# Diagonal key blocks first in the later half, side work spread by width: one change to an attention and feed-forward block

## The chip, the core and the metric

The kernel runs on one core of a Trainium2 chip. The metric is the device time of one execution in microseconds (us), and lower is better. Five engines work side by side from their own queues and meet at semaphores: TensorE (PE; its weight loads are shown apart as PEld), VectorE (DVE), ScalarE (ACT), GpSimd (POOL) and SyncE (SP), which here issues the transfers.

## What is computed

The input x is one sequence of 4096 rows of 256. The block adds to x a layer norm of causal attention over 16 heads of 16, and to that a layer norm of a gated feed-forward net with ternary weights. The change lies in the attention alone:

```python
def split_heads(t, d):
    return t.reshape(B, S, N_HEADS, d).transpose(0, 2, 1, 3)
q = split_heads(x @ w_q + b_q, D_K)
k = split_heads(x @ w_k + b_k, D_K)
v = split_heads(x @ w_v + b_v, D_V)
scores = jnp.einsum('bhsd,bhtd->bhst', q, k) * scale
causal = jnp.triu(jnp.ones((S, S), dtype=bool), k=1)
scores = jnp.where(causal, -jnp.inf, scores)
attn = jax.nn.softmax(scores, axis=-1)
out = jnp.einsum('bhst,bhtd->bhsd', attn, v)
```

## The kernel before, in words

The program has three stages: `project` makes q, k and v; `attend` runs the 16 heads one after the other; `feed_forward` does the rest. Only `attend` is touched, and the order that it plans ahead.

**Tiles and quads.** The 4096 queries are eight row tiles j of 512, the keys 32 blocks kb of 128. A tile of weights is one key block against one row tile: 128 keys on the partitions, 512 queries along them. On the diagonal (kb at or above 4j) the queries ahead of the key block are left out, so the four diagonal blocks of a row tile have 512, 384, 256 and 128 columns (`first_column`, line 342). A head has 144 tiles, taken four at a time in 36 quads g. Each of the four columns c of a quad carries one row tile of the later half (j = 7 - c) through its key blocks in rising order, and then the row tile j = c of the earlier half (`tile_of`, line 336). The later half's diagonal blocks so fall at quads 16 to 31, one column at a time; all of the earlier half's fall at quads 32 to 35.

**A tile's way.** TensorE makes the product of k and q (`product`, line 800, issued at line 807), and adds minus the row maximum with a second matmul into the same bank (`minus_max`, line 810, issued at line 816). ScalarE takes the exponential (line 645). On a diagonal tile GpSimd clears the 128 columns that straddle the diagonal (line 612). Then TensorE multiplies with the values (`values`, line 761, issued at line 776), four tiles of a quad at once, each into its own 32 partitions of one bank; the values of quad g - 1 stand behind the scores of quad g in TensorE's queue. Four banks hold scores, twelve buffers the exponentials. ScalarE copies a finished row tile out (line 628).

**Side work.** The row maxima must be known ahead of the scores, so they come from a separate pass: `max_units` (line 367) lists units of up to 512 columns, 35 for the earlier half of the rows and 98 for the later. TensorE makes a unit's scores (`side`, line 742, issued at line 751) into one of three banks, using the half of the array's rows that the product next to it leaves free; VectorE reduces the bank (lines 669 and 674). After the last unit of a half `finish_max` (line 653) closes it, a "turn" (line 758) transposes the result on TensorE, VectorE casts it (line 685), and SyncE spreads it over the rows that `minus_max` reads (line 529).

**The plan.** `side_plan` (line 398) gives each unit of a head a position, 0 to 143, four to a quad, position i belonging to tile i of that quad. In the order of a head come the units of its own earlier half that are left (29; the first `HEAD_START` = 6 were made in the head before), the 98 units of the next head's later half, whose first 34 read only upper halves of q and k (`upper`, line 393), and 6 units of the next head's earlier half. Before the change they take one position each up to 126 and six of the last seventeen. The first unit of the next head's later half stands at position 29, its last at 126, the turns at 36 and 134. A second list, `FIRST_UNITS` (line 424), runs ahead of head 0.

**Stacks.** q and k of a head lie in stacks, loaded by SyncE in halves of the sequence (`load_stack`, line 551; the pieces at line 92, then a copy into the other partitions at line 103). The upper half for the head after next is issued at the end of a head, behind the row loads and the store of the later half. TensorE waits for it at the first unit of a following head (line 796). SyncE's program is one queue: the row loads (line 524) are held until VectorE has cast the turn.

Of the kernel before, what the change touches and what calls it, by code (L numbers as in the profile page):

```python
# [9 lines left out]

# [1 line left out]

# [18 lines left out]
TOK = 512  # L33
NT = S // TOK
CB = TOK // P
# [50 lines left out]
def tile_kept(t):  # L86

    return (t % 2, TILE_STORES * (t // 2 + 1 + ST_CR))
# [244 lines left out]
NQ = CB * (NT + 1)  # L333


def tile_of(g, c):

    later = CB * (NT - c)
    return (0, NT - 1 - c, g) if g < later else (1, c, g - later)


def first_column(j, kb):

    return max(0, kb * P - j * TOK)


def on_diagonal(j, kb):
    return kb * P >= j * TOK


TILES = CB * NQ
# [5 lines left out]
ORDER = (0, 2, 1, 3)  # L357

MASKED = [sum(on_diagonal(*tile_of(n, c)[1:]) for n in range(g + 1) for c in range(CB)) for g in range(NQ)]
PSUM_SCORES, N_SCORES = 0, 4  # L360
PSUM_SIDE, N_SIDE = 4, 3
# [5 lines left out]
def max_units(half):  # L367

    tiles = list(reversed(range(NT // 2, NT) if half == 0 else range(NT // 2)))
    units = []
    for a in tiles:
        t0 = a * TOK
        for r in range(CB):
            units += [[(a * CB + r, t * TOK, TOK, 0)] for t in range(a + (r == CB - 1))]
        units.append([(a * CB + 2, t0, 3 * P, 0), (a * CB, t0, P, 3 * P)])
        if half == 1 and a in tiles[2:]:
            units.append([(a * CB + 1, t0, 2 * P, 0)])  # L380
        elif a % 2 == 0:
            units.append([(b * CB + 1, b * TOK, 2 * P, n * 2 * P) for n, b in enumerate((a, a + 1))])
    return units


def half_of(unit):
    return 0 if unit[2][0][0] >= NB // 2 else 1


HEAD_START = 6  # L390


def upper(unit):

    return all(sb_ >= NB // 2 and t0 >= S // 2 for sb_, t0, _, _ in unit)


def side_plan():

    low = max_units(1)  # L400
    high = sorted(max_units(0), key=lambda unit: not upper(unit))
    row = ([("max", 0, u) for u in low[HEAD_START:]] + [("max", 1, u) for u in high]
           + [("max", 1, u) for u in low[:HEAD_START]])
    full = CB * (NQ - CB) - 1
    plan = [(n if n < full else full + (n - full) * (TILES - full) // (len(row) - full), 0, unit)
            for n, unit in enumerate(row)]
    done = [max(at for at, _, u in plan if u[1] == ahead and half_of(u) == half) for ahead, half in ((0, 1), (1, 0))]
    plan.append((done[0] + 2 * CB, 1, ("turn", 0, 1)))
    plan.append((done[1] + 2 * CB, 1, ("turn", 1, 0)))
    plan.sort(key=lambda x: x[:2])  # L410
    return plan


def last_tile(unit):

    return max(piece[0] for piece in unit) // CB


SIDE = side_plan()
NU = len(SIDE)  # L420
assert TILES % N_PROBS == 0 and TILES % N_SCORES == 0


FIRST_UNITS = ([("max", 0, u) for u in max_units(1)[:HEAD_START // 2]]
               + [("max", 0, u) for u in sorted(max_units(0), key=last_tile)]
               + [("turn", 0, 0)] + [("max", 0, u) for u in max_units(1)[HEAD_START // 2:HEAD_START]])
N_EARLY = sum(unit[0] == "max" and last_tile(unit[2]) < NT - 1 for unit in FIRST_UNITS[:-1 - HEAD_START // 2])
N_FIRST = len(FIRST_UNITS)
CHAIN = 2

# [23 lines left out]
def heads_written_out(head):  # L454

    for h in range(H):
        head(h, h % 2)
# [13 lines left out]
def attend(nc, io, qk_d, v_all, attn_d, den_d, raw_d, weights, consts, front, exact, ident, causal, stacks,  # L471
# [6 lines left out]
    with ExitStack() as ctx:  # L478
# [27 lines left out]
        def wait(eng, s, value):  # L506

            if not isinstance(value, int) or value > 0:
                eng.wait_ge(s, value)
# [9 lines left out]
        with nc.Block() as block:  # L519

            @block.sync
            def _(sp):
                def load_rows(half, index):
                    hold(sp, side_used, index + 1, passed)
                    for part in range(2):
                        for pair in range(2):
                            group = 1 - pair if half == 0 else pair
                            at = part * (NB // 2) + pair * 2 * CB
                            sp.dma_start(row_max[group * HP + part:group * HP + part + 1,
                                                 half * 2:half * 2 + 2].bitcast(F32),  # L530
                                         neg_rows[at:at + 2 * CB, half].bitcast(F32)).then_inc(rows_loaded, 16)
# [57 lines left out]
                sp.wait_ge(constants, 4)  # L589
                load_rows(0, FIRST_UNITS.index(("turn", 0, 0)))  # L590
                heads_written_out(head)
# [7 lines left out]
            @block.gpsimd  # L599
            def _(pool):  # L600
                def head(h, u):
                    for g in range(NQ):
                        for i, c in enumerate(ORDER):
                            _, j, kb = tile_of(g, c)
                            if not on_diagonal(j, kb):
                                continue
                            n = g * CB + i
                            hold(pool, probs_made, h * TILES + (n + 1), passed)

                            c0 = first_column(j, kb)  # L610
                            cols = probs[:, n % N_PROBS, c0:c0 + P]
                            nc.gpsimd.affine_select(out=cols, in_=cols, compare_op=ALU.is_ge, fill=0.0, base=0,  # L612
                                                    pattern=[[1, P]], channel_multiplier=-1).then_inc(masked, 1)

                chain = Chain(pool, constants, 0)
                chain.link(pool.memset(row_max[:].bitcast(F32), 0.0))
                chain.link(pool.memset(ones[:].bitcast(F32), 0.0))
                for group in range(2):
                    chain.link(pool.memset(ones[group * HP:group * HP + 2].bitcast(F32), 1.0))
                heads_written_out(head)  # L620
# [31 lines left out]
            def _(dve):  # L652
# [75 lines left out]
                left = [len(max_units(0))]  # L728
                for n, unit in enumerate(FIRST_UNITS):
                    mine = left if unit[0] == "max" and half_of(unit) == 0 else None  # L730
# [10 lines left out]
            def _(pe):  # L741
# [19 lines left out]
                def values(h, u, g):  # L761

                    if g == 0:
                        if h == 0:
                            pe.wait_ge(v_done, NT * CB // 2 + CB // 2)
                        wait(pe, out_copied, h * COPIES)
                    for c in range(CB):
                        if g == CB * (NT - c):
                            pe.wait_ge(out_copied, h * COPIES + (CB - c))
                    pe.wait_ge(probs_made, h * TILES + (g + 1) * CB)  # L770
                    if any(on_diagonal(*tile_of(g, c)[1:]) for c in range(CB)):
                        pe.wait_ge(masked, h * DIAGONALS + MASKED[g])
                    for i, c in enumerate(ORDER):
                        _, j, kb = tile_of(g, c)
                        c0 = first_column(j, kb)
                        mm = nc.tensor.matmul(ps[c * Q4:(c + 1) * Q4, PSUM_OUT, c0:TOK],  # L776
                                              v_all[:, h * HV + kb * VW:h * HV + kb * VW + Q4], probs[:, (g * CB + i) % N_PROBS, c0:TOK],
                                              start=(kb == 0), stop=(kb == (j + 1) * CB - 1), skip_group_check=True)
                    mm.then_inc(values_made, 1)

                def head(h, u):
# [5 lines left out]
                    def sides(at, group):  # L787

                        while due and due[0][1][0] == at:
                            m, (_, _, unit) = due.pop(0)  # L790
                            if not unit_kept(unit, h):
                                continue
                            if unit[0] == "max" and unit[1] == 1:
                                for lower in range(1 if upper(unit[2]) else 2):
                                    if lower not in seen:
                                        pe.wait_ge(stack_loaded[lower], (h + 1) * 16 * LOADS)
                                        seen.add(lower)
                            side(unit, group, h, side_index(h, m))
# [49 lines left out]
                for t in (NT - 3, NT - 2):  # L848
                    odd, count = tile_kept(t)
                    pe.wait_ge(qk_stored[odd], count)  # L850
                for n, unit in enumerate(FIRST_UNITS):
                    if n == N_EARLY:
                        odd, count = tile_kept(NT - 1)
# [533 lines left out]
```

## Time and profile before

| | |
|---|---|
| median of 3 runs | 2424.07 us (2423.51 to 2425.12) |
| the profiled execution | 2423.58 us |
| its span, first to last instruction | 2421.6 us |
| mean granted clock of TensorE | 0.979 |
| busy: TensorE, VectorE, ScalarE, GpSimd | 2370.3, 1902.8, 1417.9, 159.1 us |
| heads 0 to 15, by first product | 180.75 us to about 1717 us |

Times of the trace are microseconds from the start of the span. Busy time of an engine is the union of its instructions; TensorE's matmuls are pipelined and their ends are modelled, so that the starts of successive quads tell more of it than its busy share. The clock is given as the share that was granted, of 2.4 GHz: 1.00, or 0.50 for 1.2 GHz.

### The profile page before, as it was taken

The page shows a single profiled execution, that of the slowest core. Times are in us where ns is not written, and L with a number is a line of the kernel's source. Part 1 is how long each engine was busy: PE and PEld are TensorE (multiplying, and loading weights), DVE is VectorE, ACT ScalarE, POOL GpSimd, SP SyncE. Part 2 cuts the span into 40 slices and gives each one's busy share as a digit, 9 for nine tenths or more (in the row PEclk, how much of TensorE's full clock was granted, in tenths as well). Part 3 has the DMA queues.
Part 4 walks back from the last instruction along what each step waited for, and adds up shares of the span by engine and source line. Part 5 has one row for each costly group of instructions (what it writes and reads, how often), then busy time and mean ns, then how long its engine had stood idle before and what let it go on. Part 6 is the DMA issues. An engine that isn't in the chain of part 4 may idle for free. (4 is left out here: it accounts for less than half of the span.)

```text
span 2421.6 us, 41960 instructions
## 1 busy us (share of the span) xinstructions
PE 2370.3 (98%) x15170; PEld 1377.2 (57%) x15170; DVE 1902.8 (79%) x4321; ACT 1417.9 (59%) x2776; POOL 159.1 (7%) x538
## 2 busy tenths in 40 slices
PE   8899999999999999999999999999799999999998
PEld 5544444444444444444444444444488888888887
DVE  6699898898898988988989889886556557556653
ACT  2207777777777777777777777778523333333341
POOL 1000100101101001001010010010100000000000
PEclk9859999999999999999999999999899999999999
DMA  5767314124043141240330422402110011001000
GB/s 187 233 209 196 56 21 76 27 50 76 4 73 56 22 76 32 45 76 9 68 65 12 76 37 40 76 19 76 40 27 10 26 36 36 9 27 35 10 1 18
DMA packets 52461, 137.19 MB, mean 57 GB/s; under 512 B 13296, under 2 KB 28144, under 8 KB 43632
## 3 DMA queue, kind: packets, MB, share of 16 engines
q1 hardware_dynamic: 52256, 134.52, 24.3%
q8 instruction: 121, 1.98, 0.4%
q14 instruction: 84, 0.69, 0.1%
HBM read 72.86 MB, written 36.96 MB: 45 GB/s over the span
## 5 line engine op out<-in xcount | busy, mean ns | idle before, releaser
L669 DVE TENSOR_REDUCE a_part_max<-ps 128x1 f32<-128x512 f32 (+3 forms) x2176 | 1273.2, 636 | 143.9 <-PE ps L751 136.8
L645 ACT ACTIVATE a_probs<-ps 128x512 f32<-128x512 f32 (+3 forms) x2304 | 1113.0, 568 | 450.6 <-PE ps L816 447.9
L751 PE MATMUL ps<-k_stack,q_stack 64*128 64x512 f32 (+3 forms) x2304 | 882.5, 438 | 10.1 <-DMA qk_parts<-p_hi 7.3
L816 PE MATMUL ps<-a_row_max,a_ones 33*128 33x512 f32 (+3 forms) x2304 | 758.3, 401 | 0.0
L807 PE MATMUL ps<-q_stack,k_stack 64*128 64x512 f32 (+3 forms) x2304 | 744.0, 406 | 3.5 <-DMA a_row_max<-a_neg_rows 3.5
L807 PEld LDWEIGHTS ps<-q_stack,k_stack 64*128 64x128 f32 x2304 | 372.4, 186 | 481.6 <-ACT a_probs L645 442.8
L776 PE MATMUL ps<-a_probs,v_all 128*32 128x512 f32 (+2 forms) x4608 | 592.8, 569 | 0.2
L751 PEld LDWEIGHTS ps<-k_stack,q_stack 64*128 64x128 f32 x2304 | 421.1, 190 | 214.0 <-DVE a_part_max L669 150.1
L816 PEld LDWEIGHTS ps<-a_row_max,a_ones 33*128 33x128 f32 x2304 | 408.8, 185 | 20.2 <-issue 6.2
L1207 PE MATMUL ps<-q_stack,ffn_h 128*128 128x512 f32 x1024 | 400.7, 391 | 0.0
L1207 PE MATMUL ps<-k_stack,ffn_h 128*128 128x512 f32 x1024 | 398.7, 389 | 0.0
L612 POOL TENSOR_SCALAR_AFFINE_SELECT a_probs<-a_probs 128x128 f32<-128x128 f32 x512 | 147.3, 293 | 1455.4 <-ACT a_probs L645 1451.4
L1207 PEld LDWEIGHTS ps<-q_stack,ffn_h 128*128 128x128 f32 x1024 | 192.3, 188 | 40.0
L1207 PEld LDWEIGHTS ps<-k_stack,ffn_h 128*128 128x128 f32 x1024 | 192.2, 188 | 39.9
L1027 ACT ACTIVATE f_ring<-ps,ffn_h_s 128x512 f32<-128x512 f32 x128 | 85.0, 687 | 216.0 <-PE ps L1207 206.9
L1117 DVE CAST q_stack<-f_ring 128x512 fp32r<-128x512 f32 x128 | 54.3, 424 | 161.3 <-ACT f_ring L1027 161.3
L776 PEld LDWEIGHTS ps<-a_probs,v_all 128*32 128x32 f32 x4608 | 90.9, 108 | 138.7 <-ACT a_probs L645 90.2
L674 DVE CUSTOM_DVE_ANT_0 ps<-ps,causal 128x128 f32<-128x128 f32 x512 | 142.7, 300 | 0.0
L1148 DVE SCALAR_TENSOR_TENSOR f_ring<-ps,ffn_w_s,f_ring 128x512 f32<-128x512 f32 x64 | 47.5, 750 | 90.4 <-ACT f_ring L1047 53.1
L1207 PE MATMUL ps<-f_xh,ffn_w 128*128 128x512 f32 x256 | 102.2, 399 | 2.1 <-DVE f_xl L1113 2.1
L1207 PE MATMUL ps<-f_xl,ffn_w 128*128 128x512 f32 x256 | 101.9, 398 | 0.0
L1118 DVE TENSOR_TENSOR k_stack<-f_ring,q_stack 128x512 fp32r<-128x512 f32 x128 | 88.6, 692 | 4.4
(84 smaller groups left out, 1246.1 us busy)
## 6 DMA issues: line engine op xcount, KB each, us to landing
k_stack<-qk_parts SPq DMA_DIRECT2D x120, 128.0 KB, 4.8
q_stack<-qk_parts SPq DMA_DIRECT2D x120, 128.0 KB, 6.1
q_stack<-q_stack SPq DMA_DIRECT2D x30, 512.0 KB, 4.2
k_stack<-k_stack SPq DMA_DIRECT2D x30, 512.0 KB, 6.6
qk_parts<-p_hi SPq DMA_DIRECT2D x8, 1024.0 KB, 4.5
qk_parts<-p_lo SPq DMA_DIRECT2D x8, 1024.0 KB, 7.5
ffn_h<-raw_h SPq DMA_DIRECT2D x2, 4096.0 KB, 14.3
p_xin<-in_x SPq DMA_DIRECT2D x8, 512.0 KB, 8.7
```

Source lines behind the costliest of these rows:

```text
L612: nc.gpsimd.affine_select(out=cols, in_=cols, compare_op=ALU.is_ge, fill=0.0, base=0, pattern=[[1, P]], channel_multiplier=-1).then_inc(ma ...
L645: nc.scalar.activation(probs[:, n % N_PROBS, c0:TOK], ps[:, PSUM_SCORES + n % N_SCORES, c0:TOK], ACT.Exp, scale=SCALE).then_inc(probs_made, 1)
L669: last = nc.vector.tensor_reduce(part_max[:, sb_, t0 // TOK:t0 // TOK + 1], ps[:, bank, col:col + w - on], AX.X, ALU.max)
L674: last = nc.vector.tensor_tensor_reduce(out=block_, in0=block_, in1=causal[:], scale=1.0, scalar=LOWEST, op0=ALU.add, op1=ALU.max, accum_o ...
L751: mm = nc.tensor.matmul(ps[:, bank, col:col + w], q_st[rows, sb_ * P:(sb_ + 1) * P], k_st[rows, t0:t0 + w], start=True, stop=True)
L776: mm = nc.tensor.matmul(ps[c * Q4:(c + 1) * Q4, PSUM_OUT, c0:TOK], v_all[:, h * HV + kb * VW:h * HV + kb * VW + Q4], probs[:, (g * CB + i) ...
L807: nc.tensor.matmul(ps[:, PSUM_SCORES + n % N_SCORES, c0:TOK], k_st[rows, kb * P:(kb + 1) * P], q_st[rows, j * TOK + c0:(j + 1) * TOK], sta ...
L816: nc.tensor.matmul(ps[:, PSUM_SCORES + n % N_SCORES, c0:TOK], ones[low], row_max[low, half * 2 + j % 2, c0:TOK], start=False, stop=True).t ...
L1027: nc.scalar.activation(ring[:, (FB + n) % N_RING], ps[:, BF + m % NF], ACT.Gelu, scale=scales[:, m:m + 1]).then_inc(gelu_done, 1)
L1117: chain.link(nc.vector.tensor_copy(dst_h, src))
L1118: nc.vector.tensor_tensor(dst_l, src, dst_h.bitcast(F32), ALU.subtract).then_inc(split_done, 1)
L1207: mm = nc.tensor.matmul(ps[:, bank], as_(w[:, k, m * P:(m + 1) * P]), as_(part[:, k]), start=(k == 0 and part is hi), stop=(k == w[:].shap ...
```

## The change

The key blocks of a later row tile are taken in a turned order: its last four, the diagonal ones, come first, then the rest from 0 on. So quads 0 to 3 are 512, 384, 256 and 128 columns wide in all four columns, quads 4 to 31 are 512 wide throughout, and quads 32 to 35 stay as they were. Since key block 0 no longer opens a row tile's sum, the flags that open and close it now come from the quad. `HEAD_START` goes from 6 to 12, with three of these twelve still ahead of the later half in the list that runs before head 0 and nine behind its turn. And the plan places units by the width of the quads: each position counts 256 columns plus the width of its quad, and the 133 units are spread evenly over that sum. By this plan the quads hold 4, 4, 2, 2, then 4 each (5 in quad 8, 3 in quads 12 and 23), and 4, 4, 3 and 1 in quads 32 to 35, turns among them. The first unit of the next head's later half stands at position 27, its last at 126, the turns at 34 and 134; position 134 also holds a unit, ahead of the turn.

```diff
 def tile_of(g, c):
     later = CB * (NT - c)
-    return (0, NT - 1 - c, g) if g < later else (1, c, g - later)
+    if g >= later:
+        return 1, c, g - later
+    return 0, NT - 1 - c, (g - CB) % later
+
+
+def opens(g, c):
+    return g == 0 or g == CB * (NT - c)
+
+
+def closes(g, c):
+    return g == NQ - 1 or g == CB * (NT - c) - 1
...
-HEAD_START = 6
+HEAD_START = 12
+FIRST_LOW = 3
...
+QUAD_FIXED = 256
+
+
+def bisect_of(ends, at):
+    return next(n for n, end in enumerate(ends) if at < end)
...
-    full = CB * (NQ - CB) - 1
-    plan = [(n if n < full else full + (n - full) * (TILES - full) // (len(row) - full), 0, unit)
-            for n, unit in enumerate(row)]
+    widths = [max(TOK - first_column(*tile_of(g, c)[1:]) for c in range(CB)) for g in range(NQ)]
+    ends = list(itertools.accumulate(QUAD_FIXED + w for w in widths for _ in range(CB)))
+    plan = [(bisect_of(ends, (n * ends[-1]) // len(row)), 0, unit) for n, unit in enumerate(row)]
...
-FIRST_UNITS = ([("max", 0, u) for u in max_units(1)[:HEAD_START // 2]]
+FIRST_UNITS = ([("max", 0, u) for u in max_units(1)[:FIRST_LOW]]
                + [("max", 0, u) for u in sorted(max_units(0), key=last_tile)]
-               + [("turn", 0, 0)] + [("max", 0, u) for u in max_units(1)[HEAD_START // 2:HEAD_START]])
+               + [("turn", 0, 0)] + [("max", 0, u) for u in max_units(1)[FIRST_LOW:HEAD_START]])
...
-                                              start=(kb == 0), stop=(kb == (j + 1) * CB - 1), skip_group_check=True)
+                                              start=opens(g, c), stop=closes(g, c), skip_group_check=True)
```

## Rows read from the trace of the kernel before

**Rows 1.** The page, busy time by engine, and the masks' group of its instructions.

```profile
PE 2370.3 (98%) x15170; PEld 1377.2 (57%) x15170; DVE 1902.8 (79%) x4321; ACT 1417.9 (59%) x2776; POOL 159.1 (7%) x538
...
L612 POOL TENSOR_SCALAR_AFFINE_SELECT a_probs<-a_probs 128x128 f32<-128x128 f32 x512 | 147.3, 293 | 1455.4 <-ACT a_probs L645 1451.4
```

**Rows 2.** Order of time, TensorE, quads 32 to 35: start, us, instruction.

```profile
848.85 0.50 PE L807 MATMUL ps<-q_stack,k_stack 64*128 64x512 f32 x2
...
851.21 0.44 PE L807 MATMUL ps<-q_stack,k_stack 64*128 64x384 f32 x1
...
853.92 0.39 PE L807 MATMUL ps<-q_stack,k_stack 64*128 64x256 f32 x2
...
855.62 0.33 PE L807 MATMUL ps<-q_stack,k_stack 64*128 64x128 f32 x2
...
857.01 0.50 PE L807 MATMUL ps<-q_stack,k_stack 64*128 64x512 f32 x1
```

**Rows 3.** Order of time, TensorE, head 7 from quad 0 to quad 9.

```profile
858.72 0.42 PE L776 MATMUL ps<-a_probs,v_all 128*32 128x128 f32 x8
859.08 0.50 PE L807 MATMUL ps<-q_stack,k_stack 64*128 64x512 f32 x1
...
861.11 1.07 PE L776 MATMUL ps<-a_probs,v_all 128*32 128x512 f32 x8
862.11 0.49 PE L807 MATMUL ps<-q_stack,k_stack 64*128 64x512 f32 x1
...
876.11 0.49 PE L807 MATMUL ps<-q_stack,k_stack 64*128 64x512 f32 x1
...
876.68 0.51 PE L751 MATMUL ps<-k_stack,q_stack 64*128 64x512 f32 x2
...
881.95 0.50 PE L807 MATMUL ps<-q_stack,k_stack 64*128 64x512 f32 x1
```

**Rows 4.** Order of time, TensorE, values of quads: middle of head 6; last head.

```profile
818.04 1.06 PE L776 MATMUL ps<-a_probs,v_all 128*32 128x512 f32 x8
...
828.88 1.07 PE L776 MATMUL ps<-a_probs,v_all 128*32 128x512 f32 x8
...
1656.86 1.06 PE L776 MATMUL ps<-a_probs,v_all 128*32 128x512 f32 x8
...
1661.45 1.06 PE L776 MATMUL ps<-a_probs,v_all 128*32 128x512 f32 x8
```

**Rows 5.** Order of time, VectorE: casts of heads 6 and 13, start of head 7.

```profile
852.43 0.28 DVE L685 CAST a_neg_rows<-ps 32x128 fp32r<-32x128 f32 x1
...
857.55 4.14 DVE L669 TENSOR_REDUCE a_part_max<-ps 128x1 f32<-128x512 f32 x7 [0.48 <-PE ps L751]
...
1527.85 0.28 DVE L685 CAST a_neg_rows<-ps 32x128 fp32r<-32x128 f32 x1
```

**Rows 6.** Order of time, SyncE: stack copies issued in heads 7 and 14.

```profile
868.55 0.59 SPq L103 DMA_DIRECT2D k_stack<-k_stack  x1
...
1544.40 0.59 SPq L103 DMA_DIRECT2D k_stack<-k_stack  x1
```

**Rows 7.** Line 103 in heads 7 and 14: these two copies' time to landing.

```profile
DMA to landing us min/median/max: 4.2/5.4/6.6
...
DMA to landing us min/median/max: 4.2/6.3/8.3
```

**Rows 8.** Stretches: length, busy by engine, granted clock, transfers' share and rate.

```profile
180.70:185.10 4.40, 4.35 (x20) 3.90 (x22) 3.38 (x6) 2.73 (x6) 0.00 (x0) 0.50 1.11 162
...
1717.80:1721.10 3.30, 0.00 (x0) 0.00 (x0) 1.45 (x3) 1.88 (x2) 0.00 (x0) 1.00 0.26 71
1721.30:1730.20 8.90, 0.00 (x0) 0.00 (x0) 7.86 (x29) 0.41 (x2) 0.00 (x0) 0.50 0.42 131
```

**Rows 9.** Order of time, TensorE, head 0: first product, first values.

```profile
180.75 0.76 PE L807 MATMUL ps<-q_stack,k_stack 64*128 64x512 f32 x1 [2.97 <-DMA a_row_max<-a_neg_rows]
...
185.73 1.06 PE L776 MATMUL ps<-a_probs,v_all 128*32 128x512 f32 x8
```

More of the change, by code:

```diff
@@ L13 @@
+import itertools
 from contextlib import ExitStack
@@ L421 @@
 assert TILES % N_PROBS == 0 and TILES % N_SCORES == 0
-FIRST_UNITS = ([("max", 0, u) for u in max_units(1)[:HEAD_START // 2]]
+FIRST_UNITS = ([("max", 0, u) for u in max_units(1)[:FIRST_LOW]]
                + [("max", 0, u) for u in sorted(max_units(0), key=last_tile)]
-               + [("turn", 0, 0)] + [("max", 0, u) for u in max_units(1)[HEAD_START // 2:HEAD_START]])
-N_EARLY = sum(unit[0] == "max" and last_tile(unit[2]) < NT - 1 for unit in FIRST_UNITS[:-1 - HEAD_START // 2])
+               + [("turn", 0, 0)] + [("max", 0, u) for u in max_units(1)[FIRST_LOW:HEAD_START]])
+N_EARLY = sum(unit[0] == "max" and last_tile(unit[2]) < NT - 1 for unit in FIRST_UNITS[:FIRST_UNITS.index(("turn", 0, 0))])
 N_FIRST = len(FIRST_UNITS)
```

## The prediction

> **What bounds the kernel now.** I read the page first [rows 1]: TensorE is busy throughout, but its ends are modelled, so that share proves little. The next view is the order of time on TensorE in one interior head, where the quads can be timed by the first product of each. In the middle of a head four quads take 10.84 us, 2.71 each; in the last head, where no maxima of a following head are made, two quads take 4.59, so 2.30 each [rows 4]. Four side units therefore cost 0.41 us a quad, 0.10 each, and the rest is TensorE's own. Quads 17 to 19 have one tile of 384, 256 or 128 columns among three of 512, and they still take 2.71: 818.04 to 828.88 is such a stretch. A narrow tile runs beside a side unit of 512 columns in the other half of the rows, and its values beside three values of 512. So half the narrow tiles save nothing today. Where all four tiles are narrow they do save: quads 32 to 35 take 2.36, 2.71, 1.70 and 1.39 [rows 2].
>
> Two other limits stand close behind. VectorE takes 0.60 us a full unit when its bank is ready: seven in a row last 4.14, the last being a shorter one of 0.55 [rows 5]; quads 0 and 1 run at that pace. And there is a transfer: the upper half of the next head's q and k stacks. SyncE issues it behind the row loads, and those follow the cast of the turned maxima near the end of the head before. In head 7 that cast starts at 852.43 [rows 5], the last copy of the stack is issued at 868.55 [rows 6] and lands 6.6 us later, 875.15 [rows 7]. The first unit that reads it, at position 29, runs at 876.68 [rows 3]. The slack is 1.5 us of a head of 96.5 (852.43 to 1527.85 is seven heads [rows 5]). In head 14 the same chain lands 24.9 us after its cast instead of 22.7 [rows 5 to 7], later than position 29 would want it. **The head is already within a microsecond or two of waiting for this transfer.**
>
> **The change, part by part.** Work per head is the same: 144 tiles, 133 units, 32 masks. What moves is their place.
>
> *Quads 0 to 6.* Quads 0 to 3 become 512, 384, 256 and 128 wide. The four value products of 512 take 1.00 (861.11 to 862.11), of 128 take 0.36 (858.72 to 859.08) [rows 3]; 384 and 256 I put at 0.78 and 0.57 on the line between. Less these, quads 34 and 35 leave 0.92 and 0.82 for scores with one unit each [rows 2]. By the new plan the quads hold 4, 4, 2, 2, 4, 4 and 4 positions with a unit. Quad 0 stays at 2.07 (857.01 to 859.08). Quad 1 is paced by VectorE, whose first two units are now a diagonal and a mixed one, so 3.03 becomes 3.2. Quad 2 is 0.92 + 0.1 + 0.78 = 1.85 with rounding, quad 3 is 0.82 + 0.1 + 0.57 = 1.5, quad 4 is 2.71 less 0.64 for values of 128, with a little lag 2.15. Quads 5 and 6 carry the units with most diagonals, 3.0 and 2.7. Sum 16.5, against 19.10 now (857.01 to 876.11) [rows 3]: **2.6 us less**. The masks of quads 0 to 3 add a wait ahead of their values; GpSimd needs 0.29 each [rows 1], 1.2 a quad, and the values come a whole score stage after the exponentials, so I cost this at nothing, and at 0.3 a quad should the cover fail.
>
> *The first unit of the next head.* Only 23 maxima of a head's own are left in it, so the first one ahead stands at position 27 instead of 29, in a shorter run-up: about 1.5 before the end of quad 6, 15.0 us after the head's first product instead of 19.7. It waits for the stack. TensorE runs in order, so behind that wait are the second half of the score, the values of quad 5 and all of quad 7; ScalarE and VectorE run dry.
>
> *Quads 32 to 35.* They take 4, 4, 3 and 1 side entries instead of 1, 3, 1 and 1. The half's last maximum still stands at 126, and its closing chain on VectorE frees no bank for some 0.7 us; in quads 7 and 8, which hold that chain and four units each, the two take 5.84 (876.11 to 881.95) [rows 3] instead of 5.42, so +0.4. Quad 32: 2.71 + 0.4 = 3.1, which is 0.75 more. Quad 33 gets units at 133 and 134 ahead of the turn, both at the pace of VectorE: its cast starts 2.15 after the quad's first product instead of 1.22 (851.21 to 852.43 [rows 2, 5]), 0.95 later. Quads 33 and 34 grow by about 0.2 each. So the head's end falls some 4.2 behind the cast; now it is 4.58. The row loads after the cast are part of either figure, and I let them bound it from 4.1 to 4.6.
>
> *When the stack lands.* The chain from cast to landing is SyncE's and the transfers' own: 22.7 in head 7 and 24.9 in head 14 [rows 5 to 7]; the 14 chains lie between 22.5 and 24.9, with a mean of 23.4. The change touches none of its steps. After the change it lands 23.4 - 4.2 = 19.2 after the head's first product, for a unit ready at 15.0: **TensorE waits about 4.2 us a head**, 14 heads long. Bounds are 2.5 and 6.
>
> *The new cycle.* With such a wait the head is a loop: cast, 23.4 to the landing, then the work to the next cast. Now that work is 948.92 - 876.68 = 72.24 (the cast of head 7 one head after 852.43). It grows by the way from position 27 to 29 (rest of quad 6 1.42, then 0.57 into quad 7, 1.99), by 0.75 in quad 32 and 0.95 up to the cast; it shrinks by 0.48, the closing chain that now passes inside the wait, and by 0.2, two positions left empty. That is 75.25. The loop is 98.65 against 96.49: **+2.16 a head, 30.2 over 14**.
>
> *The clock.* TensorE idle for 4 us has a second price. Between 1717.80 and 1721.10 it ran nothing at full clock, and from 1721.30 the granted clock was 0.50 [rows 8]. At the start of head 0 it was 0.50 for 4.4 us of dense work [rows 8], and the score stages of quads 0 and 1 took 4.98 (180.75 to 185.73 [rows 9]) against 1.71 + 2.03 in head 7 [rows 3]: 1.2 us lost, part of it hidden behind VectorE. After the wait VectorE has no backlog, so less hides; all of 4.4 us at half speed would be 2.2. I take 1.7 for each wait, **24 over 14**, bounds 0 and 35. The Trainium skill's page "TensorE: Matmul & The Clock Gate", section "HAM oscillation — how this bites in real kernels", tells of a loop whose waits for transfers send each next burst of matmuls back to the lower clock; by that rule every head pays. The trace agrees as far as it goes, with its 0.50 after 1721.
>
> *The ends.* The six more units ahead of head 0 run while its row loads are under way, for 0.3 to 0.9. Head 0 has its stack asked for at its very start and keeps its gain; the last head makes no units ahead and waits for nothing, and loses part of its gain because its quads 16 to 31 have no units for narrow tiles to hide behind today. Together, with the shorter hand-over, -1.4, bounds -4 and +2.
>
> **The sum.** The profiled execution took 2423.58, 2.0 more than its span, and the median is 0.5 above it. 30.2 + 23.8 - 1.4 = 52.6 more; on the median 2476.7, say 2476.
>
> **The rivals.**
> First, the clock holds, or falls after few of the waits: 2424 + 30.2 - 1.4 = 2453. For it: 4 us is not much longer than the 3.3 after which the idle clock was still full [rows 8]. Against it: the lower clock followed that very idle stretch.
> Second, on the other side: the run-up is not exposed and the head keeps what its front gains. Per head that is -2.6 for the front, -0.2 for two empty positions, +1.5 for the tail, -1.3; over 15 heads -19, so 2405. It decides at one point: the chain from cast to landing would have to be at most 4.2 + 15.0 = 19.2 us. The shortest of the 14 is 22.5, and nothing in the change shortens it.
> Third, the waits come but half as long, because quads 0 to 6 don't shrink as I think, VectorE being the pace; then the loop is still 98.65, since what the front loses the wait loses too, but the clock is less often let down: 2453 to 2465. The loop depends on tail and transfers alone.
> Fourth, the clock also drops in the eight narrow quads or stays low longer: 1 us a head more, 2490 and above. In today's narrow quads it stays at full.
>
> **How the numbers follow.** Forecast with the clock falling, 2476: 0.50. Waits at full clock or in between: 0.27. Worse: 0.08. Front gain kept, 2405: 0.09. Something cancelling near nothing: 0.06. The range takes in the first two with the bounds of the chain (0.7 us a head either way, 10 us): 2440 to 2492. A measurement of this kernel can tell about 0.2%, 4.85 us; faster 0.09, same 0.05, slower 0.86.
>
> **What would show it.** Right: TensorE's weight load of line 751's group waits for the stack copy about 4 us in each of 14 heads, 50 to 65 us in total; it happens in quad 6; casts stand 98 to 101 us apart; quads 2 and 3 take 1.9 and 1.5; the granted clock has a dip after each wait. Wrong: casts closer than 96.5 us, or no wait for the stack at all; or a wait with an even clock (first rival). If the values of quads 0 to 3 wait for GpSimd, my zero for the masks was wrong.

## The result, and the profile after

The changed kernel takes 2487.53 us (median of 6 runs, 2485.29 to 2490.20) against 2424.99 for the kernel before (6 runs beside it): ratio 1.0259, 95% interval 1.0247 to 1.0270, 62.5 us slower. The profiled execution took 2485.29 with a span of 2483.3; the mean granted clock fell from 0.979 to 0.965. The forecast was 2476 with a range of 2440 to 2492.

All new line numbers are 20 higher than before: side units L771, casts L705, products L827. The page first: busy time by engine, and the masks' group.

```profile
PE 2383.9 (96%) x15170; PEld 1380.7 (56%) x15170; DVE 1906.3 (77%) x4321; ACT 1427.3 (57%) x2776; POOL 155.8 (6%) x538
...
L632 POOL TENSOR_SCALAR_AFFINE_SELECT a_probs<-a_probs 128x128 f32<-128x128 f32 x512 | 144.0, 292 | 1520.7 <-ACT a_probs L665 1513.2
```

The work is the same as in [rows 1], to the instruction. What is new shows in the waits (us in total, times, longest). After:

```profile
PEld ps L771 <- DMA k_stack<-k_stack: 53.4, 14, 5.2
PE ps L771 <- DMA k_stack<-k_stack: 47.3, 14, 4.8
```

Before:

```profile
PEld ps L751 <- DMA k_stack<-k_stack: 1.5, 3, 0.9
PE ps L751 <- DMA k_stack<-k_stack: 0.5, 1, 0.5
```

One wait for the stack copy in each of 14 heads. Next the order of time on TensorE around the start of head 7 (start, us, instruction; idle time before it and its releaser in brackets): the narrow tail, then head 7 up to quad 7.

```profile
874.68 0.50 PE L827 MATMUL ps<-q_stack,k_stack 64*128 64x512 f32 x1
...
877.95 0.44 PE L827 MATMUL ps<-q_stack,k_stack 64*128 64x384 f32 x2
...
881.00 0.38 PE L827 MATMUL ps<-q_stack,k_stack 64*128 64x256 f32 x1
...
882.93 0.33 PE L827 MATMUL ps<-q_stack,k_stack 64*128 64x128 f32 x2
...
884.32 0.49 PE L827 MATMUL ps<-q_stack,k_stack 64*128 64x512 f32 x1
...
889.69 0.39 PE L827 MATMUL ps<-q_stack,k_stack 64*128 64x256 f32 x2
...
891.39 0.32 PE L827 MATMUL ps<-q_stack,k_stack 64*128 64x128 f32 x1
...
893.07 0.49 PE L827 MATMUL ps<-q_stack,k_stack 64*128 64x512 f32 x1
...
899.32 0.39 PE L827 MATMUL ps<-q_stack,k_stack 64*128 64x512 f32 x1
...
902.29 0.79 PE L771 MATMUL ps<-k_stack,q_stack 64*128 64x512 f32 x1 [2.40 <-DMA k_stack<-k_stack]
...
903.01 1.93 PE L796 MATMUL ps<-a_probs,v_all 128*32 128x512 f32 x8
904.88 0.79 PE L827 MATMUL ps<-q_stack,k_stack 64*128 64x512 f32 x1
```

Quads 32 to 35 take 3.27, 3.05, 1.93 and 1.39, against 2.36, 2.71, 1.70 and 1.39 in [rows 2]. Quads 2 and 3 of head 7 take 1.70 (889.69 to 891.39) and 1.68. The product of position 27 runs at 899.32, 15.00 after the head's first. The unit that belongs to it waits until 902.29, and then a matmul of 512 columns takes 0.79 instead of 0.49, and eight values 1.93 instead of 1.06 [rows 4]. The reason stands in the stretches of that time (length, busy by engine, granted clock, transfers' share and rate):

```profile
884.32:899.30 14.98, 14.85 (x133) 8.20 (x131) 13.70 (x47) 10.49 (x27) 5.10 (x19) 1.00 0.71 123
...
902.30:909.10 6.80, 6.80 (x30) 2.48 (x30) 3.35 (x5) 2.77 (x5) 0.00 (x0) 0.52 0.83 115
909.10:916.00 6.90, 6.82 (x53) 3.32 (x51) 5.50 (x12) 4.24 (x8) 0.00 (x0) 1.00 0.78 157
```

Around the end of the wait the granted clock falls to 0.50, that is 1.2 GHz, from 901.95 to 908.77 (the stretch of 6.80 shows 0.52 because it reaches 0.3 us past that), and 30 matmuls take the time of 53. Each of the 14 waits has such a dip at its end: in six heads it is 3.41 us long and begins 0.2 to 0.7 after the landing, in eight it is 6.83 long and begins 0.2 to 2.5 ahead of it. The kernel before has none between 185 us, in head 0, and the end of the heads.

Three more views: the casts on VectorE give the cycle of a head, SyncE's order of time shows when the stack copy is issued, and the list of transfers issued between 893 and 903 us (count, KB each, us from issue to landing) how long it takes.

```profile
880.04 0.27 DVE L705 CAST a_neg_rows<-ps 32x128 fp32r<-32x128 f32 x1
...
980.84 0.27 DVE L705 CAST a_neg_rows<-ps 32x128 fp32r<-32x128 f32 x1
```

```profile
895.65 0.59 SPq L104 DMA_DIRECT2D k_stack<-k_stack  x1
```

```profile
k_stack<-k_stack SPq DMA_DIRECT2D x1, 512.0 KB, 6.6
```

The copy lands at 895.65 + 6.6 = 902.2, 22.2 after the cast, and the next cast follows 78.6 later. The same reading over heads 1 to 14, as means:

| us | before | after |
|---|---|---|
| cast to first product of the head | 4.63 | 4.27 |
| cast to landing of the stack | 23.36 | 23.17 |
| first product to the product of the first unit's position | 19.33 | 15.00 |
| landing to next cast | 73.14 | 77.91 |
| cycle, cast to cast | 96.50 | 101.08 |

4.58 more a head, times 14 heads, is 64 us. The ends give back the rest, the last head above all: from its first product to the end of its last values 86.63 instead of 88.71.

### The profile page after: what moved, and what is told of

It reads as the page before. It is cut to its first block and busy times, and to the rows that moved or that the text cites. A ratio compares the mean times of both kernels' runs of the same rounds, so it can differ in the third digit from the quotient of the medians.

```text
span 2483.3 us, 41800 instructions
## 1 busy us (share of the span) xinstructions
PE 2383.9 (96%) x15170; PEld 1380.7 (56%) x15170; DVE 1906.3 (77%) x4321; ACT 1427.3 (57%) x2776; POOL 155.8 (6%) x538
## 5 line engine op out<-in xcount | busy, mean ns | idle before, releaser
L771 PE MATMUL ps<-k_stack,q_stack 64*128 64x512 f32 (+3 forms) x2304 | 892.9, 444 | 60.4 <-DMA k_stack<-k_stack 47.3
L827 PE MATMUL ps<-q_stack,k_stack 64*128 64x512 f32 (+3 forms) x2304 | 756.0, 412 | 0.0
L827 PEld LDWEIGHTS ps<-q_stack,k_stack 64*128 64x128 f32 x2304 | 375.3, 189 | 473.0 <-ACT a_probs L665 408.7
L796 PE MATMUL ps<-a_probs,v_all 128*32 128x512 f32 (+3 forms) x4608 | 587.0, 582 | 0.0
L771 PEld LDWEIGHTS ps<-k_stack,q_stack 64*128 64x128 f32 x2304 | 424.2, 194 | 267.3 <-DVE a_part_max L689 135.5
L796 PEld LDWEIGHTS ps<-a_probs,v_all 128*32 128x32 f32 x4608 | 91.7, 109 | 144.1 <-ACT a_probs L665 95.7
```

Source lines behind the costliest of these rows:

```text
L771: mm = nc.tensor.matmul(ps[:, bank, col:col + w], q_st[rows, sb_ * P:(sb_ + 1) * P], k_st[rows, t0:t0 + w], start=True, stop=True)
L827: nc.tensor.matmul(ps[:, PSUM_SCORES + n % N_SCORES, c0:TOK], k_st[rows, kb * P:(kb + 1) * P], q_st[rows, j * TOK + c0:(j + 1) * TOK], sta ...
```

## The experiments

Two questions. Is it the wait for the stack, with its clock dip, that costs the 62 us, or something else that the change brought (narrow quads, masks, denser units)? And what would the change be worth without it? Each kernel was timed beside the kernel before, at 2423.6 to 2424.8 us; ratios are to that time. Cycles and landings are means over heads 1 to 14.

### The parts alone

The new order of key blocks with the old plan and `HEAD_START` 6:

```diff
-HEAD_START = 12
+HEAD_START = 6
...
-    widths = [max(TOK - first_column(*tile_of(g, c)[1:]) for c in range(CB)) for g in range(NQ)]
-    ends = list(itertools.accumulate(QUAD_FIXED + w for w in widths for _ in range(CB)))
-    plan = [(bisect_of(ends, (n * ends[-1]) // len(row)), 0, unit) for n, unit in enumerate(row)]
+    full = CB * (NQ - CB) - 1
+    plan = [(n if n < full else full + (n - full) * (TILES - full) // (len(row) - full), 0, unit)
+            for n, unit in enumerate(row)]
```

> Only the order of key blocks is changed; the plan and its head start of six units are those of before. Theory: quads 0 to 3 hold four units each and run at VectorE's 0.6 us a unit, so the run-up to position 29 shrinks by no more than a microsecond and the stack is waited for by 0 to 1 us; the tail is that of before. 2408 to 2424. Rival (the order itself makes the loss, by waits for masks or short quads): 2440 or more.

Measured: 2417.53 (2414.99 to 2420.24), ratio 0.9976 (0.9966 to 0.9986). And the old order with the new plan and `HEAD_START` 12:

```diff
-    if g >= later:
-        return 1, c, g - later
-    return 0, NT - 1 - c, (g - CB) % later
+    return (0, NT - 1 - c, g) if g < later else (1, c, g - later)
```

> Only the plan is changed (head start of twelve, units spread by width); the key blocks keep the order of before. Theory: the first unit of the next head stands at position 24, about 16 us after the head's first product, the stack lands at about 19, so TensorE waits some 3 us and the clock dips in most heads; quads 32 to 35 are as full as in the changed kernel. A head of 99.5 to 101.5, 2470 to 2497. Rival (the plan is harmless by itself): 2415 to 2430.

Measured: 2477.56 (2469.88 to 2488.48), ratio 1.0235 (1.0211 to 1.0259). So the order by itself gains and the plan loses by itself. Waits and two stretches of the plan's kernel, before and behind a wait in head 6:

```profile
PEld ps L769 <- DMA k_stack<-k_stack: 28.9, 14, 2.8
PE ps L769 <- DMA k_stack<-k_stack: 24.5, 14, 2.5
```

```profile
796.00:801.00 5.00, 3.26 (x28) 1.69 (x25) 3.32 (x19) 2.40 (x5) 0.00 (x0) 1.00 1.02 216
801.10:804.50 3.40, 3.40 (x19) 1.69 (x17) 2.57 (x4) 2.28 (x4) 0.00 (x0) 0.51 1.03 145
```

With the old order the front of a head is longer, so the first unit (here at position 24) comes 16.3 us after the head's first product instead of 15.0, and the waits are half as long. The loop barely changes: 23.1 from cast to landing, and then 75.9 to the next cast in the seven heads without a dip. The profiled execution has dips in the other seven, and there the same way takes 77.1 to 77.4 with a dip of 3.41 us and 78.4 with one of 6.83. **That is the price of a dip within one kernel: 1.4 and 2.5 us.** The 2.5 rests on one head here; in the changed kernel, against the same 75.9, the six dips of 3.41 give 1.4 as well and the eight of 6.83 a mean of 2.5. Without a dip the loop is 23.1 + 75.9 = 99.0 here, and 101.08 less a mean dip of 2.0 = 99.1 in the changed kernel: what the narrow front saves, the wait takes back.

### The wait taken away, the change kept

`load_stack` is cut in two: the pieces of the next upper half (`first_of_stack`) are issued ahead of the row loads, their copies (`rest_of_stack`) right behind the rows, and the store comes last:

```diff
                         hold(sp, scores_made, h * TILES + LATER, passed)
+                        if h < H - 2:
+                            first_of_stack(h + 2, 1)
                         load_rows(0, side_index(h, following))
-                        store(h, 0, range(CB), CB)
                         if h < H - 2:
-                            load_stack(h + 2, 1)
+                            rest_of_stack(h + 2, 1)
+                        store(h, 0, range(CB), CB)
```

> The changed kernel, but SyncE issues the eight first pieces of the next upper stack half ahead of the row loads, and the copies into the other partitions right behind them, ahead of the store. Theory (the loss is TensorE's wait for that stack and the low clock after it): the stack lands some 10 us earlier, the wait of about 4 us in quad 6 and the clock's dip vanish in all 14 heads, a head falls from 101.1 us to 96.1 (the length of head 0, which has no wait, less its slower first quads), plus up to 0.7 where the rows now queue behind the pieces: 2412 to 2428 us. Rival (the loss sits in the narrow quads and in the fuller tail, and the wait only takes up time that would be lost anyway): 2465 or more.

Measured: 2419.94 (2418.49 to 2422.36), ratio 0.9986 (0.9976 to 0.9995). The stack lands 10.9 after the cast, no wait for it is left, no dip, clock 0.979, and the cycle is 96.34. A smaller step, the stack ahead of the store only:

```diff
                         load_rows(0, side_index(h, following))
-                        store(h, 0, range(CB), CB)
                         if h < H - 2:
                             load_stack(h + 2, 1)
+                        store(h, 0, range(CB), CB)
```

> The changed kernel with one step of SyncE's order turned round: the next upper stack half is loaded behind the row loads but ahead of the store of the later half, whose eight transfers took 2.8 us of the queue. Theory (the wait follows the landing of the stack one to one): the landing comes 2.8 us sooner after the cast, the wait falls from about 3.8 us to about 1, a cycle from 101.1 to 97.0 to 98.3 us, the lower end where the clock no longer dips (1.2 to 1.4 us a dip by the two runs before): 2430 to 2450. Rival (the wait is set by something else in the queue, such as the sharing of the transfer engines): under half of that, 2460 or more.

Measured: 2419.51 (2418.53 to 2422.03), ratio 0.9983 (0.9973 to 0.9992): 68 us less than the changed kernel (67 when each is taken against the kernel before beside it), from one swap in SyncE's program. That is below the expected 2430 to 2450. Its waits:

```profile
PEld ps L771 <- DMA k_stack<-k_stack: 15.3, 15, 1.6
...
PE ps L771 <- DMA k_stack<-k_stack: 5.5, 10, 0.9
```

The landing came 2.75 earlier (20.42 after the cast), as expected. The gain was larger than expected: the lower end had no dip either, but priced the dip at 1.2 to 1.4, and it was 2.0, as the sum below shows. A wait of about 1 us is left, and landing to cast is 75.90, the same as in the undisturbed heads of the plan's kernel. 20.42 + 75.90 is the cycle of 96.32. The changed kernel has 23.17 + 77.91: of the 4.76 between them the transfer is 2.75 and the dip 2.01.

### The wait kept, the clock held

17 useless matmuls of 128 rows and 512 columns into the bank of the first unit, issued ahead of TensorE's wait:

```diff
+                                        if lower == 0 and h > 0:
+                                            keep_busy(side_index(h, m))
                                         pe.wait_ge(stack_loaded[lower], (h + 1) * 16 * LOADS)
...
+                    def keep_busy(index):
+                        wait(pe, side_used, index - (N_SIDE - 1))
+                        for _ in range(FILL):
+                            nc.tensor.matmul(ps[:, side_bank(index), 0:TOK], q_st[:, 0:P], k_st[:, 0:TOK],
+                                             start=True, stop=True)
```

> The changed kernel with 17 matmuls of 128 x 512 of no use, about 3.7 us at full clock, put ahead of the wait for the stack in heads 1 to 14, into the side bank that the next unit overwrites. Theory (the low clock after the wait costs 1.2 to 2.2 us a head): the granted clock stays at 1.00 through the heads and the time falls by 17 to 30 us, to 2457 to 2470. Rival (the dip costs nothing, since other engines pace the quads behind the wait): 2484 to 2492.

Measured: 2469.60 (2468.32 to 2470.28), ratio 1.0186 (1.0169 to 1.0203), 17.9 less than the changed kernel by doing more. Order of time on TensorE in head 7, and the stretch over the same place:

```profile
893.66 4.16 PE L827 MATMUL ps<-k_stack,q_stack 128*128 128x512 f32 x17
897.74 0.50 PE L772 MATMUL ps<-k_stack,q_stack 64*128 64x512 f32 x1
...
898.17 1.06 PE L797 MATMUL ps<-a_probs,v_all 128*32 128x512 f32 x8
```

```profile
899.10:906.00 6.90, 6.82 (x54) 3.23 (x52) 5.42 (x10) 4.24 (x8) 0.00 (x0) 1.00 0.62 93
```

The clock holds at 1.00, values take 1.06 again, and landing to cast is 76.61. That is 0.7 above the 75.90 of the last kernel, because the filling reaches past the landing: in 12 of 14 heads the first unit starts 0.6 to 1.2 us behind it. Counted from the start of that unit, the way to the next cast is 75.80 here, 75.86 in the last kernel and 77.87 in the changed one: with the wait kept and the clock held, the 2.0 of the dip are gone. The times agree less sharply. 14 times 0.7 is 10; with the 17.9 (16.5 when each kernel is taken against the kernel before beside it) that is 26 to 28 for 14 dips, 1.9 to 2.0 each. Without dips and filling, the wait alone would leave about 2460, an estimate: 2469.6 less 10.

### A better version, and two misses

The new order and old plan, with the pieces issued early:

```diff
-HEAD_START = 12
+HEAD_START = 6
... (the old plan, and SyncE's order as in the early version above)
```

> The new order of key blocks with the plan of before, and the next upper stack half asked for ahead of the row loads. Theory: the order alone already starts the first unit ahead 18.8 us after the head's first product, where the stack lands, so only the few heads that waited gain: 0 to 6 us less than the order alone, less what the row loads lose behind the pieces, 2412 to 2420. Rival (the transfer order helps by itself, wait or no wait): 2405 or less.

Measured: 2449.18 (2447.34 to 2451.59), ratio 1.0103 (1.0086 to 1.0120): a miss, 29 us above the upper end. Its waits, and TensorE ahead of head 7:

```profile
PEld ps L842 <- DMA a_row_max<-a_neg_rows: 28.4, 15, 3.2
PE ps L842 <- DMA a_row_max<-a_neg_rows: 24.2, 15, 3.0
```

```profile
866.35 0.64 PE L811 MATMUL ps<-a_probs,v_all 128*32 128x256 f32 x8
868.33 0.50 PE L842 MATMUL ps<-q_stack,k_stack 64*128 64x512 f32 x1 [1.33 <-DMA a_row_max<-a_neg_rows]
```

Now the rows are late: from cast to first product 6.17 instead of 4.6, and in seven heads the clock falls around that wait too. SyncE's queue in this kernel, and then in the early version of the changed kernel, at the same place (start, us, instruction):

```profile
860.77 1.81 SPq L93 DMA_DIRECT2D q_stack<-qk_parts  x4
862.71 2.65 SPq L553 DMA_DIRECT2D a_row_max<-a_neg_rows  x4
```

```profile
848.45 1.82 SPq L93 DMA_DIRECT2D q_stack<-qk_parts  x4
852.18 2.65 SPq L553 DMA_DIRECT2D a_row_max<-a_neg_rows  x4
```

With the changed kernel's fuller tail the last piece is issued 1.9 us before the first row load; with the old thin tail the cast comes earlier and the rows follow the pieces 0.1 us behind. From the first row load's issue to the head's first product it is 5.6 us here (862.71 to 868.33) and 3.9 there (852.18 to 856.10). That the small row loads stand in line behind 128 KB pieces fits these times. The Trainium skill's page "DMA: Bandwidth & Descriptors", section "Queues, rings and completion order", has a transfer's semaphore step land only after every earlier write of the same transfer engine. The two times fit that; a run that varies that gap alone was not made, so the cause stays argued.

The changed kernel with the early pieces, and units that touch the diagonal spread one to a quad instead of a run of them:

```diff
-    row = ([("max", 0, u) for u in low[HEAD_START:]] + [("max", 1, u) for u in high]
-           + [("max", 1, u) for u in low[:HEAD_START]])
+    own = [("max", 0, u) for u in low[HEAD_START:]]
+    ahead = [("max", 1, u) for u in high]
+    heavy = [u for u in own + ahead if diagonal(u[2])]
+    full = [u for u in ahead if not diagonal(u[2])]
+    row = [u for u in own if not diagonal(u[2])]
+    while heavy or full:
+        row += heavy[:1] + full[:3]
+        heavy, full = heavy[1:], full[3:]
+    row += [("max", 1, u) for u in low[:HEAD_START]]
```

> The changed kernel with the stack asked for early, and the units that touch the diagonal spread one to a quad over quads 4 to 24 instead of standing in bursts in quads 0, 3 to 7 and 9 to 15. Theory (what the narrow quads gain is given back in quads where VectorE has two or more such units, 2.93 to 3.31 us instead of 2.71): these quads come to 2.71 to 2.8, a head from 96.3 to 93.8 to 94.8, less one wait of some 6 us in head 0, whose stack lands later: 2390 to 2405. Rival (these quads are long for another cause, the turn or the copies out): 2415 or more.

Measured: 2427.43 (2426.04 to 2430.88), ratio 1.0014 (1.0004 to 1.0024): the second miss. Quads 4 to 24 now hold one such unit each, and eight of them still took 2.84 to 3.56, so runs of such units are not what makes all of the long quads long. Quads 4 to 15 took 0.7 less together than in the early version, but quad 16, where the turn now stands, took 3.56 instead of 2.72, and the cycle stayed at 96.35. What makes the other seven long was not run by itself. The 7.5 us above the early version are lost in head 0, which took 105.8 instead of 96.7: the first unit of head 1 now stood at position 17 and waited for its stack, and the clock was at 0.50 for 13.65 us from 191.97 on:

```profile
PEld ps L798 <- DMA k_stack<-k_stack: 6.4, 1, 6.4
PE ps L798 <- DMA k_stack<-k_stack: 6.0, 1, 6.0
```

The traces show where the front's gain goes, and it is for the most part not in quads 4 to 24 (us, means over heads 1 to 14):

| quads | before | new order, old plan | early version |
|---|---|---|---|
| 0 to 6 | 19.10 | 18.55 | 17.01 |
| 7 to 9 | 9.06 | 9.11 | 9.24 |
| 10 to 15 | 16.76 | 16.76 | 16.96 |
| 16 to 31 | 43.38 | 43.44 | 43.32 |
| 32 to 35 | 8.20 | 8.16 | 9.81 |

Under the new plan quads 2 and 3 hold two entries each instead of four, and quads 32 to 35 twelve together instead of six. The front gains 2.09, and the tail gives 1.61 of it back; the old plan with the new order gains only 0.55 but pays nothing in the tail. A plan with the thin front and the old tail was not run.

Last, the swap of stack and store, with the new order and the old plan, and with the kernel before:

```diff
                         load_rows(0, side_index(h, following))
-                        store(h, 0, range(CB), CB)
                         if h < H - 2:
                             load_stack(h + 2, 1)
+                        store(h, 0, range(CB), CB)
```

> The new order of key blocks with the old plan (as in e3_order_only), and SyncE loads the next head's upper-half stack after the rows but ahead of the store, as in e5_before_store. In e3 the upper half landed 23.2 us after the cast and 18.6 us after the head's first product, just when the first unit that reads it came up (18.8), which left some 5 us of short waits in all. Theory (the transfer only has to be in before the first unit; nothing of the tail pays for a store that goes a little later): landing 20.4 us after the cast, no waits for the stack, cycle 95.9 to 96.0 us, no dip of the clock, 2411 to 2417 us. Rival (the store that now waits behind the stack holds back a buffer that VectorE needs, or the rows queue as in e6): cycle 96.5 or more, 2424 us or more.

> The kernel before with that one swap alone: the next head's upper-half stack after the rows but ahead of the store. The kernel before waited some 2 us in all for the stack. Theory (earlier landing is worth what the wait was, and nothing where there was no wait): 2421 to 2426 us, no difference that can be told. Rival (the swap helps by itself, so that what e5_before_store won was not the wait): 2415 us or less, a cycle of 96.0 us or less.

Measured: 2416.72 (2415.32 to 2418.79), ratio 0.9968 (0.9956 to 0.9980), and 2424.40 (2423.69 to 2426.51), ratio 0.9999 (0.9990 to 1.0008). The short waits that the new order alone still had,

```profile
PEld ps L771 <- DMA k_stack<-k_stack: 3.0, 3, 1.2
PE ps L771 <- DMA k_stack<-k_stack: 1.7, 3, 0.8
```

are gone, and the casts of the faster kernel stand 95.94 apart:

```profile
848.90 0.28 DVE L705 CAST a_neg_rows<-ps 32x128 fp32r<-32x128 f32 x1
...
944.84 0.28 DVE L705 CAST a_neg_rows<-ps 32x128 fp32r<-32x128 f32 x1
```

In both kernels the landing comes 3.0 earlier. In the kernel before that buys nothing (cycle 96.47 against 96.50): only three heads waited, 1.5 us in all. The new order with the old plan is faster than both kernels, by 0.32% with the swap and 0.24% without; the two intervals overlap.

## Why the prediction was right, and where its sizes were off

**The bound** was read rightly. The transfer of the upper half stack had 1.5 us of slack [rows 3, 6, 7], and a plan that moved its first reader forward by 4.3 us ran into it. The wait is in quad 6, in 14 heads, 53.4 us in total (50 to 65 forecast), 3.9 a head from position 27 to the landing (4.2 forecast).

**The front.** Position 27 stands at 15.00, as put, and in part by luck: quads 0 to 5 take 14.1 instead of 13.8, and the position comes 0.9 into quad 6 instead of 1.2. Quads 0 to 6, in the early version that doesn't wait, take 17.0 instead of 16.5: quads 0, 3, 4 and 6 are 0.14 to 0.24 longer than put, and only quad 2 is much shorter (1.69; its terms add up to 1.80, not the 1.85 given). So quads 2 and 3, forecast at 1.9 and 1.5, came out alike. Casts stand 101.08 apart in the mean, just above the forecast 98 to 101. The masks cost nothing, as assumed: in the changed kernel no wait of the values is put down to GpSimd, and those for ScalarE's weights total 95.7 us against 90.2.

**The chain** was 23.17 for 23.4, the hand-over 4.27 for 4.2. The working of the latter (0.95 later for the cast, 0.2 each for quads 33 and 34) gives 4.0; the quads grew by 0.34 and 0.23, the cast by 0.87.

**The new cycle is the step that was mis-sized**: "That is 75.25" for landing to cast. Without a dip it measured 75.90. Against the working there, in the swapped version, quads 7 to 9 gave back 0.26 instead of 0.48, since only quad 9 became shorter while quads 7 and 8, now with the turn, grew; quads 10 to 31 grew by 0.13 (10 to 15 by 0.21), where the prediction took off 0.2 for two empty positions; quad 32 grew by 0.92 and not 0.75. **The clock** is the second: 1.7 for each wait, measured 2.0. It went by a stretch of 4.4 us at 0.50, and the 14 dips were 5.4 long in the mean. Together 0.65 + 0.3 - 0.2 (the chain) = 0.7 a head, 10 us over 14, which is the distance from the forecast's rise of 52.6 to the measured 62.5.

**The rivals.** The first, a clock that holds, is out: 14 dips at 14 waits. Its time of 2453 would have been about 2460, estimated from the filled kernel. The Trainium skill's page "TensorE: Matmul & The Clock Gate", section "HAM oscillation — how this bites in real kernels", has every wait of such a loop followed by the lower clock. Here that was so in 14 of 14 heads, at 2.9 to 5.3 us from the first unit's position to the landing, but in the plan's kernel, at 1.3 to 2.9 us, in only seven of 14. The second named the right switch (chain against run-up), and the swap threw it, but its price was too hopeful: 2405 was expected of a kept front gain and 2419.5 came, since the cycle without a wait is 96.3 and not 95.2. The front gains 2.1 and not 2.6, and the rest of the head gives nearly all of it back, quads 32 to 35 above all. The third did not occur in the changed kernel; the plan's kernel shows it: shorter waits, same loop, fewer dips. The fourth did not occur: the clock is full in the narrow quads.

## What to carry to other kernels

When a plan moves work forward, look up for each moved reader when its data land; a transfer with 1.5 us of slack is a wall, and behind it any gain turns into waiting. A wait of TensorE costs more than its length when the clock falls behind it: here 2.75 us of later landing cost 4.76 a head. Before giving up such a change, look at what stands ahead of the transfer in its queue: one store moved behind it was worth 68 us here, and nothing in the kernel that did not wait.

## What the runs showed of the hardware that was not expected

Around the waits of the changed and the plan's kernel the dips of the clock came in two lengths, 3.41 and 6.83 us, and cost 1.4 and 2.5 us of a head. Work at half speed all through them would lose half of their length, 1.7 and 3.4, if none of it were hidden. In the plan's kernel waits of nearly the same length had a dip in some heads and none in others, and its four runs spread over 19 us (2469.88 to 2488.48) where the other changed kernels spread over 2 to 5; that the number of dips differs from run to run would explain it. The mean granted clock of these runs points that way, from 0.974 in the fastest to 0.967 in the slowest, but the dips of only one execution were profiled. Useless matmuls ahead of a wait made the kernel faster by 16.5 to 17.9 us.
